# One row-maximum operation for both heads of a step, with the PSUM banks dealt out anew

**Profiler page.** The page is one execution under the profiler, slowest core; times in us unless marked ns, Lnnn a source line. Parts: engine busy times, 40 slices in busy tenths (PEclk is TensorE's granted clock), DMA queues, the critical chain, the costliest instruction groups (busy, mean ns, idle before and its releaser), DMA issues.

```text
span 669.6 us, 10836 instructions
## 1 busy us (share of the span) xinstructions
PE 471.6 (70%) x3546; PEld 295.1 (44%) x3546; DVE 402.0 (60%) x974; ACT 277.5 (41%) x554; POOL 202.3 (30%) x333
## 2 busy tenths in 40 slices
PE   4928645787318379992298998988999988557644
PEld 2716533675317378991012333333333332345534
DVE  2633434554643856431288878988879940478984
ACT  1423223133202123340003767767767888244431
POOL 6312213545360920003767345451330000111000
PEclk9978768878857779996555989988979989777877
DMA  7941442212113116731211113141221000000000
GB/s 227 290 179 66 163 180 83 84 56 66 62 55 84 32 33 140 145 81 41 55 40 26 27 31 66 26 82 41 42 50 24 3 3 1 1 8 8 17 16 16
DMA packets 43141, 44.35 MB, mean 66 GB/s; under 512 B 4415, under 2 KB 36814, under 8 KB 42318
## 3 DMA queue, kind: packets, MB, share of 16 engines
q1 hardware_dynamic: 40606, 39.24, 21.0%
q0 software_dynamic: 2048, 4.20, 2.4%
q10 hardware_dynamic: 432, 0.20, 0.2%
HBM read 19.80 MB, written 20.38 MB: 60 GB/s over the span
## 4 chain that ended last, share of the span: by engine, by line
PE 35%; DVE 32%; SPq 12%; POOL 6%; issue 5%; ACT 5%; DMA 4%; DVEq 0%; POOLq 0%; ACTq 0%
DVE mx L1104 14%; SPq L484 6%; PE ps L1379 5%; PE ps L1491 5%; PE ps L1392 4%; PE ps L1432 4%; DVE w1s L1094 3%; PE ps L1416 3%; DMA xin<-in_x_dram 3%; PE ps L1257 2%; POOL routed_dram L587 2%; PE ps L1536 2%; SPq L452 2%; ACT pT L796 2%; SPq L458 2%
## 5 line engine op out<-in xcount | busy, mean ns | idle before, releaser
L1104 DVE TENSOR_REDUCE mx<-ps 128x1 f32<-128x512 f32 x256 | 160.8, 684 | 28.4 <-PE ps L1416 26.5
L796 ACT ACTIVATE pT<-ps 128x512 f32<-128x512 f32 x256 | 139.2, 598 | 38.9 <-PE ps L1432 35.5
L1491 PE MATMUL ps<-pT,vst 128*32 128x256 f32 x1024 | 88.4, 419 | 2.5 <-ACT oraw L714 0.8
L1416 PE MATMUL ps<-kst,qst 49*128 49x512 bf16 x256 | 72.7, 438 | 20.5 <-DVE mx L1104 10.4
L571 POOL TENSOR_TENSOR veps_x<-mv_x,eps 128x2 f32<-128x2 f32 x32 | 6.3, 197 | 238.2 <-DVE mv_x L883 238.1
L1432 PE MATMUL ps<-qst,kst 52*128 52x256 bf16 x512 | 53.7, 288 | 6.6 <-ACT pT L796 6.2
L1379 PE MATMUL ps<-uTs,w1s 128*128 128x128 f32 x312 | 45.6, 293 | 17.4 <-DVE uTs L1096 17.2
L646 POOL DMA_INDIRECT yin<-expert_out_dram,comb_i x32 | 31.5, 986 | 77.8 <-DMA expert_out_dram<-oraw 69.1
L1379 PEld LDWEIGHTS ps<-uTs,w1s 128*128 128x128 f32 x312 | 41.1, 205 | 19.9 <-DVE uTs L1096 18.8
L780 ACT ACTIVATE hm<-ps 128x512 f32<-128x512 f32 x39 | 23.3, 596 | 61.8 <-PE ps L1379 61.7
L1432 PEld LDWEIGHTS ps<-qst,kst 52*128 52x128 bf16 x512 | 16.8, 95 | 67.5 <-issue 64.5
(11 more groups left out here) (260 smaller groups left out, 875.8 us busy)
## 6 DMA issues: line engine op xcount, KB each, us to landing
routed_dram<-qst SPq DMA_DIRECT2D x16, 512.0 KB, 5.5
k_stack_dram<-kparts SPq DMA_DIRECT2D x48, 128.0 KB
kst<-k_stack_dram SPq DMA_DIRECT2D x16, 384.0 KB, 4.8
qst<-qparts SPq DMA_DIRECT2D x90, 32.0 KB
oraw<-routed_dram SPq DMA_DIRECT2D x39, 64.0 KB, 2.0
expert_out_dram<-oraw SPq DMA_DIRECT2D x39, 64.0 KB, 1.7
ctxn<-in_ctx_dram SPq DMA_DIRECT2D x8, 256.0 KB, 6.5
ew<-in_L_ffn_w_dram SPq DMA_DIRECT2D x1, 2048.0 KB, 9.5
```

The costliest lines, as they stand in the source:

```text
L796: a.activation(pT1[:, (t * STEPS + m) % PB, o].rearrange("p j s -> p (j s)"), sT.slot((t, m, o)), ACT.Exp, scale=scale1).then_inc(sT.free( ...
L1104: last = v.tensor_reduce(mx1[:, i, o, g:g + 1], s1.slot((r, n, o)), AX_X, ALU.max)
L1416: mm(s, qst[own, g, i * P:(i + 1) * P], kst[own, g], start=not masked, stop=True)\
L1491: last = mm(ov.slot((b, g))[32 * j:32 * j + 32], vsts[b % 2][:, k, 4 * g + j, :], pT1[:, (b * STEPS + m) % PB, j % 2, j // 2, :], start=(k ...
```

**Old kernel.**

| what | value |
|---|---|
| median of 3 runs | 671.3 us (671.25 to 675.23) |
| profiled execution | 671.55 us, span in the trace 669.6 us |
| TensorE matmul busy | 471.6 us (70%) |
| VectorE busy | 402.0 us (60%), of it the row maxima 160.8 us in 256 operations |
| ScalarE busy | 277.5 us (41%), of it the exponentials 139.2 us in 256 operations |
| between 400 and 430 us | TensorE 27.28 us, VectorE 26.94 us, ScalarE 22.78 us of 30 |
| between 520 and 550 us | TensorE 27.28 us, VectorE 19.96 us, ScalarE 24.70 us of 30 |
| largest item of the chain that ended last | the row maxima on VectorE, 14% of the span |

**Task.**

```python
qh = _project(q, w_q)
kh = _project(k, w_k)
vh = _project(v, w_v)
scores = jnp.einsum('bhqd,bhkd->bhqk', qh, kh) / math.sqrt(D_K)
scores = jnp.where(mask == 0, NEG_INF, scores)
attn = jax.nn.softmax(scores, axis=-1)
out = jnp.einsum('bhqk,bhkd->bhqd', attn, vh)
```

**Modification.** The two heads' scores of a unit go to two neighbouring banks, and one reduction reads both and writes two maxima per partition. The ring of the scores has two slots of two banks (before: three of one). The ring of the turned scores has two slots of one bank (before: three). The unit signals once, after its second head.

```diff
-        s1 = ring("scores1", [banks(0), banks(1), banks(2)],
-                  [(r, n, o) for r in range(B) for n in range(UNITS) for o in range(2)])
-        sT = ring("turned1", [banks(3), banks(4), banks(5)],
+        s1 = ring("scores1", [banks(0, 2), banks(2, 2)],
+                  [(r, n) for r in range(B) for n in range(UNITS)])
+        sT = ring("turned1", [banks(4), banks(5)],
                   [(r, m, o) for r in range(B) for m in range(STEPS) for o in range(2)])
...
             def maxima(r, n):
                 g, i = divmod(n, QT)
-                for o in range(2):
-                    v.wait_ge(*s1.filled((r, n, o)))
-                    last = v.tensor_reduce(mx1[:, i, o, g:g + 1], s1.slot((r, n, o)), AX_X, ALU.max)
-                    last.then_inc(s1.free((r, n, o)), 1)
-                    if n >= UNITS - 2:
-                        v.wait_ge(*s1.taken((r, n, o)))
+                v.wait_ge(*s1.filled((r, n)))
+                v.tensor_reduce(mx1[:, i, :, g:g + 1], s1.slot((r, n)).rearrange("p (o k) -> p o k", o=2), AX_X,
+                                ALU.max).then_inc(s1.free((r, n)), 1)
+                if n >= UNITS - 2:
+                    v.wait_ge(*s1.taken((r, n)))
...
+                    s1.claim(pe, (r, n))
                     for o in range(2):
-                        s1.claim(pe, (r, n, o))
-                        s = s1.slot((r, n, o))
+                        s = s1.slot((r, n))[:, o * K:(o + 1) * K]
                         if masked:
                             mm(s, identb[:], maskq[:, i], start=True, stop=False)
                         own = slice(64 * o, 64 * o + MAXROW)
-                        mm(s, qst[own, g, i * P:(i + 1) * P], kst[own, g], start=not masked, stop=True)\
-                            .then_inc(s1.full((r, n, o)), 1)
+                        last = mm(s, qst[own, g, i * P:(i + 1) * P], kst[own, g], start=not masked, stop=True)
+                    last.then_inc(s1.full((r, n)), 1)
```

**Estimate beforehand.** It took a TensorE-ScalarE loop of 1.64 us a step as the bound: 222 us for the exponentials against 204.8, 2 us gained in the maxima and 2 lost to the clock, so 671.3 + 17 = 688 us, range 678 to 699.

**Effect.** Run time went up by 5.0%.

The changed kernel took 706.2 us (median of 4 runs, 702.8 to 707.8), the kernel before 671.3 us in the same series. The ratio is 1.050, 95% interval 1.044 to 1.056: slower by 35 us, above the range of 678 to 699 us. The profiled execution took 707.06 us, its span is 704.9 us.

The account below looks back on a forecast made before the run.

Parts of the forecast that it names:

- The loop of 1.64 us a step: Turned scores and exponentials: two banks make TensorE wait for both exponentials; 0.43 + 1.08 + 0.13 us, no shorter step possible.
- The sum over the steps: Stage of the exponentials: 128 x 1.64 = 210 us plus 12 us of stalls, 222 us against 204.8, 17 us more.
- The stall at the hand-over of the maxima: Seven hand-overs of the row maxima: 1.7 us each stays on top of the loop, 12 us in all.
- The clock: Stretches at a lower clock, where TensorE's own work exceeds the loop: 2 us back to the loss.
- The wide maximum's own gain: VectorE's row maxima: the merge saves about 0.09 us a step; 21 x 0.09 = 2 us ahead of the first exponentials.
- The way to the other side: Loop hides beneath VectorE's work, 0.09 us saved in most steps, near 662 us; faster by over 1% had chance 0.07.

**Why the direction was right and the size was wrong.**

The main cause of the measured outcome, 706.2 us against 671.3: the two heads' turned scores (keys by queries, one bank for each head, of which ScalarE takes the exponentials) lost their third PSUM bank, and TensorE claims both of the two left before its first product. So it waits for both exponentials of the step before. A step, from one start of turned scores to the next, can't be shorter than 0.43 us to the first exponential, 1.08 us for two exponentials and 0.13 us back, 1.64 us, where 77 of 127 steps had taken 1.23 us on average. The kernel before with the third bank taken away and nothing else changed took 712.0 us; the changed kernel with the second bank's claim moved behind the first head's products took 667.9 us.

- **The loop of 1.64 us a step: right.** The prediction made it the shortest step possible. 71 of the changed kernel's 127 steps last 1.60 to 1.67 us.
- **The sum over the steps: this step failed.** The prediction charged 128 x 1.64 us plus 12 us of stalls at the hand-over of the maxima, 222 us, against 204.8 us, which is 1.60 us a step, and so found +17 us. But 1.60 us was the mean of 77 steps of 1.23 us and 50 steps of 2.18 us. A floor lifts the short ones and takes nothing from the long ones: the sum of max(1.64, step) over the steps of the kernel before is 235.4 us against their 203.9 us, +31.5 us, and could have been read beforehand. Measured: 238.9 us, and 240.0 us for the exponentials, +35.2. Above the floor of 1.64 us a step the prediction charged 12 us, all of it at the hand-over; the trace has 30.6 us there, 9.6 of them at the hand-over.
- **The stall at the hand-over of the maxima: near.** In that step TensorE transposes a sample's finished row maxima, which go back into the query operand. It was expected at 1.64 + 1.7 us in seven samples; it lasted 3.28 to 3.47 us in the first five (mostly 3.89 before) and 2.35 and 2.13 us in the last two, 9.6 us above the floor where 12 had been charged. What the sum left out are the other long steps. Where ScalarE copies the transposed attention output for the output projection before it takes the exponentials up, the step went from 2.03 to 2.53 us, because both exponentials now lie behind the copy: the seven such steps hold 6.0 us above the floor. The two steps with the previous sample's output transposes (mostly 1.70 and 1.88 us) hold another 4 us, and most of the remaining 11 us lie in steps at the lower clock (such as 1.98 and 3.13 us).
- **The clock.** It isn't the main cause. The prediction charged 2 us for it; how much of the 11 us just named the change brought isn't separated, as the kernel before has such steps too. Over the stage of the exponentials its mean was 0.89, and 0.92 before. In the third sample of the changed kernel it was full over the stretch of 1.64 us steps, so the floor isn't the clock's, and low behind the hand-over of the maxima (length, busy us of TensorE products, weight loads, VectorE, ScalarE and GpSimd, mean granted clock, DMA share, GB/s):

```profile
425.00:445.00 20.00, 15.19 (x171) 5.92 (x170) 16.48 (x26) 13.05 (x27) 6.80 (x10) 1.00 0.09 21
445.00:455.00 10.00, 9.03 (x64) 2.62 (x68) 4.50 (x5) 5.39 (x11) 4.88 (x8) 0.56 0.59 102
```

- **The wide maximum's own gain: right in the lead-in, where VectorE was the limit.** One reduction for both heads was expected to gain 2 us ahead of the first exponentials; measured 3.2 (26.8 us in place of 30.0 from the first maximum to the first exponential). Under the loop it brought next to nothing to the steps: with narrow maxima and two turned banks they sum to 239.3 us, with wide ones to 238.9. One wide operation has a median of 1.226 us, two narrow ones 2 x 0.682 us, and back to back the wide ones started 1.13 us apart (ten in 11.39 us) against 1.20 for a narrow pair (twenty in 12.05 us). So the merge saves 0.07 us a step; the prediction had 0.09. The Trainium skill, page "VectorE: DVE Perf Modes", section on the TRN2 errata, prices an operation from PSUM to SBUF at 120 cycles plus one per element at 0.96 GHz; an estimate by it is 0.66 us for 512 elements and 1.19 us for 1,024. The medians of 0.682 and 1.226 us agree with it within 4%.
- **The way to the other side, a loop hidden beneath VectorE's work so that the merge shortens most steps, to 662 us: didn't happen.** The time comes back by a way outside the prediction, which took the order of the claims as given. With the first head's bank claimed and filled before the second is claimed, the short steps are back (1.11 to 1.56 us), and there the wide maxima with their four banks are worth 21 us: 667.9 us against 688.8 us with narrow ones over three banks. So the loop was a price of two banks together with the claim of both ahead of the first product. With narrow maxima two banks and the new order still took 16 us more than three banks and the old one (688.8 against 672.4 us); what those 16 us are owed to stays open.
- The turned scores fill all 128 partitions of their banks. The Trainium skill, page "PSUM — Partial Sum Buffer", section "PSUM bank collisions raise a hardware error", asks for semaphores by bank (or by bank and quadrant), not by address, as two engines must not be in one bank and quadrant at once. By that, a third turned bank could not be had by letting two rings share the column halves of one; no run here shows it.

**What to carry to other kernels.**

Ring depth and claim order go together. With as many slots as one step fills, a producer that claims all before its first write waits for the consumer's whole step, and one that claims each slot just before it fills it waits only for that slot. When a change puts a floor under a step, list the steps and sum max(floor, step); here the mean of 1.60 us hid that 77 of 127 steps lay below the floor and that the long ones absorbed nothing. The sum gave +31.5 us beforehand, where +35 was measured. And work taken off an engine that isn't the limit doesn't show: with the loop closed, the merged maxima left the steps at 238.9 us against 239.3. With it open, the merged maxima and their fourth bank together were worth 21 us; no run tells the merge from the bank.

**What the runs showed of the hardware.**

Two heads' products use different rows of the array (partitions 0 to 51 and 64 to 115). Alternated, the four products of a step took 0.39 us; one head after the other, where nothing held them up, 0.40 to 0.42 us. I had expected the alternation to be worth 0.2 us.

The clock behind the hand-over of the maxima is not a matter of the stop alone. All in head order with two turned banks: with narrow maxima over three banks, the second sample's hand-over step of 3.80 us was followed by 8 us at a mean granted clock of 0.57, in which three steps took 7.2 us; in the kernel with wide maxima the step lasted 2.76 us, the clock stayed at 1.00 and the three steps took 4.5 us. At the third sample's hand-over, with the same 3.80 us, the clock stayed up. At the fifth sample's it fell in the wide kernel too, behind a step of 2.77 us. So the lower clock can cost more than the stop itself, 2.7 us against 1.0 at the second sample, and no run here tells when it comes.
